# Issuing the stores of the first two units from SyncE, behind the loads of the first eight

## The edit

The stores of units 0 and 1 (four halves) are issued by SP after the loads of units 0 to 7 and ahead of the load of unit 8, each once its half is complete. ACT issues the stores from unit 2 on as before. The semaphores that the stores raise, and those that later loads wait for, are the same.

```diff
+    HELD = 2
...
             for u in range(1, SLOTS):
                 for h in range(HALVES):
                     load(u, h)
+
+            for u in range(HELD):
+                for h in range(HALVES):
+                    sp.wait_ge(out_kept, kept_before(u, h + 1))
+                    sp.dma_start(dram_part(out, u, h), slot_part(u, h)).then_inc(out_stored[u][h], 16)
             for u in range(SLOTS, UNITS):
                 for h in range(HALVES):
...
-                if u:
+                if u > HELD:
                     store(u - 1, 0)
                 if u + 2 < UNITS:
                     keep(u + 2, 0, 2)
                 if u + 1 < UNITS:
                     exponential(u + 1)
-                if u:
+                if u > HELD:
                     store(u - 1, 1)
```

## The computation

```python
y = einsum('oc,bchw->bohw', w_ptg, x) + b_ptg        # x: (4, 64, 504, 504) fp32, y: 48 channels
y = pad(y)                                           # to multiples of 16 * 8
y = pixel_unshuffle(y, 8)                            # 8x8 pixels become one token
yb = blocks_of_4_by_4_tokens(pixel_unshuffle(y, 4))  # (blocks, 16 tokens, 3 * 1024)
qn, qt, g = yb[..., :1024], yb[..., 1024:2048], yb[..., 2048:]
sa = softmax(einsum('bik,bjk->bij', qn, qt), axis=2)
o = einsum('bij,bjc->bic', sa, g)
o = pixel_shuffle_back(o)[:, :, :504, :504]          # 16 channels
return einsum('oc,bchw->bohw', w_out, o) + b_out + x
```

## Baseline

| | |
|---|---|
| time, median of 2 runs | 208.38 us (208.0 to 208.75) |
| profiled execution, its own time | 209.31 us |
| its span on the slowest core | 207.8 us (the other cores 202.1 to 207.7 us) |
| busy: TensorE, VectorE, ScalarE | 176.1, 137.8, 77.5 us |
| moved by DMA | 65.69 MB, mean 316 GB/s |
| queue q1 (loads) | 32.79 MB, 56.2% of 16 engines' span |
| queue q10 (stores) | 32.57 MB, 39.7% of 16 engines' span |
| chain that ended last | TensorE 45%, DMA 32%, VectorE 11% |

### One profiled run, no edit

The page is one execution under the profiler, slowest core; times in us unless marked ns, Lnnn a source line. Parts: engine busy times, 40 slices in busy tenths (PEclk is TensorE's granted clock), DMA queues, the critical chain, the costliest instruction groups (busy, mean ns, idle before and its releaser), DMA issues.

```text
span 207.8 us, 5325 instructions; the slowest of 8 cores (202.1 to 207.8 us)
## 1 busy us (share of the span) xinstructions
PE 176.1 (85%) x2087; PEld 57.2 (28%) x2087; DVE 137.8 (66%) x240; ACT 77.5 (37%) x158; POOL 2.5 (1%) x12
## 2 busy tenths in 40 slices
PE   6197989999999999999999999999998698787100
PEld 1023232424242423232232323232323133232000
DVE  0003247879797979697887878887875687976900
ACT  2045635353535353534343534343443344210000
POOL 1000000000000000000000000000002000000000
PEclk9999999999999999999999999999999999999755
DMA  5999999999999999999999999999999999999991
GB/s 145 223 311 329 339 313 342 324 326 317 332 318 324 328 320 319 332 321 321 322 327 303 323 328 307 336 318 320 333 315 316 358 384 354 336 351 356 388 331 56
DMA packets 9527, 65.69 MB, mean 316 GB/s; under 512 B 1184, under 2 KB 1312, under 8 KB 5408
## 3 DMA queue, kind: packets, MB, share of 16 engines
q1 hardware_dynamic: 4896, 32.79, 56.2%
q10 hardware_dynamic: 4608, 32.57, 39.7%
HBM read 32.79 MB, written 32.57 MB: 315 GB/s over the span
## 4 chain that ended last, share of the span: by engine, by line
PE 45%; DMA 32%; DVE 11%; issue 4%; ACT 2%; DVEq 0%; ACTq 0%; SPq 0%
PE PS L355 26%; DMA out<-X 16%; DMA X<-x 12%; DVE X L311 8%; PE PS L409 7%; PE PS L388 6%; PE PS L369 5%; DMA par<-params 4%; DVE OF L299 2%; ACT QKG L215 2%; PE PS L375 1%; DVE GT L294 1%; DVEq L48 0%; ACT QKG L217 0%; SPq L164 0%
## 5 line engine op out<-in xcount | busy, mean ns | idle before, releaser
L355 PE MATMUL PS<-X,par 128*32 128x512 f32 (+2 forms) x768 | 95.8, 600 | 7.5 <-DMA par<-params 4.2
L311 DVE SCALAR_TENSOR_TENSOR X<-PS,par,X 128x512 f32<-128x512 f32 (+2 forms) x128 | 84.3, 722 | 0.0
L220 ACT ACTIVATE QKG<-PS,par 128x496 f32<-128x496 f32 (+1 forms) x84 | 57.0, 680 | 68.9 <-PE PS L355 65.6
L294 DVE STREAM_TRANSPOSE GT<-QKG 128x1024 f32<-128x1024 f32 x16 | 19.9, 1245 | 32.6 <-ACT QKG L217 17.5
L409 PE MATMUL PS<-OF,par 32*128 32x512 f32 (+2 forms) x256 | 36.5, 626 | 4.4 <-DVE X L311 3.5
L355 PEld LDWEIGHTS PS<-X,par 128*32 128x32 f32 x768 | 19.3, 110 | 60.7 <-issue 58.9
L299 DVE STREAM_TRANSPOSE OF<-PS 128x1024 f32<-128x1024 f32 x16 | 20.0, 1249 | 5.4 <-PE PS L388 5.4
L369 PE MATMUL PS<-QKG 128*64 128x64 f32 x512 | 19.4, 226 | 4.4 <-issue 2.8
L388 PE MATMUL PS<-GT,PT 32*32 32x256 f32 x512 | 21.6, 386 | 0.1
L369 PEld LDWEIGHTS PS<-QKG 128*64 128x64 f32 x512 | 16.7, 137 | 18.0 <-issue 18.0
L409 PEld LDWEIGHTS PS<-OF,par 32*128 32x128 f32 x256 | 10.6, 182 | 13.8 <-issue 13.5
(11 more groups left out here) (14 smaller groups left out, 15.3 us busy)
## 6 DMA issues: line engine op xcount, KB each, us to landing
X<-x SPq DMA_DIRECT2D x16, 1024.0 KB, 24.8
out<-X ACTq DMA_DIRECT2D x16, 1024.0 KB, 24.4
X<-x SPq DMA_DIRECT2D x14, 992.0 KB, 25.5
out<-X ACTq DMA_DIRECT2D x14, 992.0 KB, 27.5
X<-x SPq DMA_DIRECT2D x2, 768.0 KB, 24.0
out<-X ACTq DMA_DIRECT2D x2, 768.0 KB, 10.1
par<-params SPq DMA_DIRECT2D x1, 160.0 KB, 11.6
par<-params SPq DMA_DIRECT2D x1, 51.5 KB, 7.7
```

What stands on the lines that cost most here:

```text
L220: nc.scalar.activation(kept, made, ACT.Identity, bias=bias[:, kind:kind + 1]).then_inc(qkg_kept, 1)
L294: nc.vector.transpose(GT[:, g, :, :, :].rearrange("p q c f -> p c q f"), QKG[:, G, g, :, :].rearrange("p c (q t) -> p c q t", q=TILES)).th ...
L311: nc.vector.scalar_tensor_tensor(out=place, in0=made, scalar=bias[:, OUT_BIAS:OUT_BIAS + 1], in1=place, op0=ALU.add, op1=ALU.add).then_inc ...
L355: mm = nc.tensor.matmul(PS[quarter(r), proj_bank(u, j), 0:row_size(u)], W[:, kind, :], slot_rows(u, h, r, 1), start=True, stop=True)
```

## Forecast, written ahead of the run

Transfers were taken to bound the kernel, with DMA full in nearly every window from 10 us on. Some 40 us less mixing gives back 2.4 us: 208.4 - 2.4 gives 206.0 us, range 201.5 to 211.5.

## Timing with the edit

Slower: a run takes 3.6% more time than it did.

| | before | after |
|---|---|---|
| median time | 208.26 us (10 runs, 207.58 to 209.61) | 216.24 us (11 runs, 214.48 to 219.77) |
| ratio, 95% interval | | 1.0358 [1.0321, 1.0395] |
| span of the profiled slowest core | 207.8 us (core 2) | 214.7 us (core 1) |
| TensorE waits for loads of X | 3.1 us | 14.6 us |
| q1, bytes moved | 32.79 MB | 36.92 MB (4.13 MB of it stores) |

The account below looks back on a forecast made before the run.

Parts of the forecast that it names:

- strongest way to the slower side: Loads of units 8 and 9 wait behind held stores, every later load 5 us later: 213 us; slower by over 2%, chance 0.16.
- transfers bound the kernel: From 10 us on the DMA share is 1.00 in nearly every window; TensorE waits only 3.1 us for X.
- the first eight units would be loaded by about 55 us: With 4 MB of stores taken out of 30 to 55 us, eight units' loads (16.4 MB) are through at about 55 us.
- unit 8 could be there near 88 us: Unit 8, needed near 93 us, could be there near 88, so TensorE should not starve; slack is thin.
- the last unit's load would land near 166 us: At the kernel's end, 2.4 us given back by less mixing puts the last load's landing near 166 us.
- its rival: Units 8 and 9 load behind late held stores, later loads 5 us late: 213 us; slower by over 2%, chance 0.16.
- 178 GB/s for loads to 144 for stores: Mixed traffic would need 0.55 + 0.39 = 0.94 of the engines at pure rates, so mixing costs about 6%.
- 40 us less of mixed traffic would give back 2.4 us: Loads alone to about 55 us, then pure stores to about 76 us, avoid some 40 us of mixing: 2.4 us, an estimate.
- computing caps a gain at about 4 us: At the end, TensorE's own pace limits how early the last unit's projection starts, capping the gain at roughly 4 us.
- the 165 of the forecast: At TensorE's own pace the last unit's projection would start at about 165 us, against 169.3 us before.

## Looking back

### Why the prediction was wrong

The prediction was 206.0 us, a little faster, in a range up to 211.5; the kernel went from 208.26 to 216.24 us. Its strongest way to the slower side, loads of units 8 and 9 behind the held stores, gave 213 us and a chance of 0.16; that is the way it went, and it was undersized: it took every later load to come 5 us later, and unit 8's first half came 12.1 us later.

The main cause: from about 55 to 75 us the loads' queue moved almost nothing but the four held stores (4.14 MB, where the kernel before moved 3.22 MB of loads), and the head start gained before that, 1.94 MB, was smaller. At 100 us the loads were 1.29 MB behind. Loads and stores then had the same rate, 159 GB/s each, so this is 8.1 us that never came back. On top of it the queue's packets were moved further out of order: when unit 8's first half landed, 1.23 MB of later loads had already been moved, for 0.59 MB before, which is another 4.0 us. That half landed at 90.2 us instead of 78.1, TensorE had no loaded unit ahead of it any more, it waited 14.6 us for loads in place of 3.1, and it started the last unit at 182.1 us in place of 169.3. Fewer stores were left behind the computing, and the time rose by 8.0 us.

What shows that the queue did it: with the same held stores placed earlier in it, among the loads of units 6 and 7, unit 8's load was issued 9.2 us earlier than in the change and still landed 3.0 us later, and the kernel took 217.8 us. With all stores in the stores' own queue and unit 0's two issued 4 to 9 us late by ScalarE, unit 8's load was issued 2.5 us earlier than in the change and landed 18.3 us earlier, the loads' queue took 164.1 us from first to last packet (170.1 before, 178.4 in the change), and the kernel took 209.4 us.

Point by point:

- **That transfers bound the kernel: right.** The DMA share is about 1.00 up to 175 us in both profiles.
- **That the first eight units would be loaded by about 55 us: right.** q1 had moved 16.59 MB by then.
- **That unit 8 could be there near 88 us, 5 us before its need near 93, that TensorE would therefore not starve, and that the last unit's load would land near 166 us: the step that failed.** The sum had no term for the loads that the held stores displace in their own queue; only its rival had one. TensorE was ready for unit 8 at 88.7 us, its halves landed at 90.2 and 96.3 us, and the last unit's first half at 179.3 us. The date of 88 us was not far off in bytes; the landing came later because later loads were moved ahead of it, and the reserve of 5 us was not there. From then on the rates decide. The prediction split them 178 GB/s for loads to 144 for stores; the queues' own packets give 1339 against 1338 and 159 GB/s against 160 in 100 to 160 us of the kernel before. At 159 GB/s a unit of some 2.05 MB arrives every 12.9 us, not every 11.5, while TensorE takes 10.5. The loads live off the head start that they have when both queues begin to share; 4.13 MB of stores in front of them spend it. TensorE was already waiting for X at 80 to 100 us, where before it did not wait before 140 us.
- **That 40 us less of mixed traffic would give back 2.4 us: wrong.** The stretch with almost only stores hardly ran faster. In 5 us windows of after it shows 423, 344, 310 and 248 GB/s from 55 to 75 us, 331 on average; the kernel before, with both kinds, moved 312, 319, 328 and 340 there, 325 on average. The 347 to 372 GB/s of the end of the kernel were not to be had in the middle.
- **That computing caps a gain at about 4 us: right in its number, incomplete as a limit.** With all stores on ScalarE's queue and unit 0's late, TensorE reached the last unit at 165.0 us, the 165 of the forecast, 4.3 us earlier than before. But the stores then took 14.8 us after VectorE's end in place of 10.4, and the kernel gained nothing. Total bytes look like a second cap, with the kernel before close to both.
- **What the sum left out at the end:** computing ended 13.5 us later on the profiled core (210.8 for 197.4 us), and 6.5 us of it came back because fewer stores were left to drain (3.9 for 10.4 us). The difference is the 6.9 us between the spans. (The two profiled cores are different ones; by the medians of the eight cores computing ended 9.9 us later and the spans are 7.1 us longer.) The DMA engines stood half idle at 190 to 200 us: time that was paid for earlier.

It is not only the order in the queue that can do this. With the same stores issued by GpSimd in a third queue, but not before 58 us, the kernel took 215.6 us as well: the slots came free 8 to 13 us later than in the change, the loads of units 8 and 9 had to wait for them, and their queue moved 0.20 MB from 55 to 75 us. With three units held (217.5 us) the loads resumed at 75 us as with two. With one unit held the kernel took 211.8 us, half the loss, although the loads had moved as many bytes by 100 us (20.55 and 20.59 MB): there 0.20 MB of later loads had gone ahead when unit 8's first half landed, for 1.23 MB with two, and it landed at 85.0 us, before TensorE needed it. Why the packets keep their order better there stays open.

### What to carry to other kernels

Where DMA is full, the queue that a transfer is put in decided the share of its kind here: count packets per queue in a window in which all have work, and count how far each kind is at the moment when sharing starts. Look at landings too, and not only at bytes moved: a load can land several us after the queue has moved as many bytes as stand up to it. Holding stores back pays only if the loads really use the time; bytes of the other kind in the loads' queue, or slots that wait for held stores, take it away again. And a kernel with full DMA has two ends to balance, the last load with the computing behind it, and the last store: moving one forward moved the other back.

### What the runs showed of the hardware

- Packets are shared evenly between queues although the packets of loads take longer: in 100 to 160 us of the kernel before q1 has 61.6% of the engines' time and q10 38.0%, for 9.54 and 9.59 MB. The share of time does not show how bytes are shared. In 60 to 75 us of the change, where both queues carry stores, the shares of time are 50.5% and 50.7% for 307 and 314 packets.
- Loads of one queue are not moved strictly in order, and how far they stray differed between the runs. When unit 14's second half landed, 0.65 MB of later loads had been moved in the kernel before, 0.54 MB with one unit held, 1.08 MB in the change and 1.31 MB with three units held.
- Almost pure stores begin fast and slow down. All eight cores of the change moved 408 to 427 GB/s at 55 to 60 us, where the last packets of the loads are still among them, and 233 to 277 GB/s at 70 to 75 us. The Trainium skill (HBM Reference, Specifications (TRN2)) gives about 358 GB/s for a core when both cores of a pair stream. All eight cores were above that figure at once over these 5 us; over the 20 us from 55 to 75 they had 323 to 337, below it. Why the rate falls is not shown.
- ACT's first store starts late. In the kernel before it was issued at 36.5 us, its issue took 3.83 us where others take 0.34, and q10's first packet came at 44.2 us; in the change, where ACT issues its first store at 55.7 us, it came at 59.1 us.
